# Cross-attention and routed experts: eight resident bias rows, and the first result plane asked for in steps

## Chip, cores and metric

The kernel runs on one core of one Trainium2 chip. The metric is the device time in microseconds of one execution; the number of a kernel is the median of its runs.

## What is computed

One layer of cross-attention on 1024 tokens (4 x 256) of width 512, and then a routed expert layer. The change lies in the second half:

```
x = x + cross_attention(layernorm(x), context, Wq, Wk, Wv, Wo)
y = layernorm(x)
logits = y @ W_gate + b_gate                     # 8 experts
top_idx = top_k(logits, 2)
y_all = relu(einsum('bsd,edh->bseh', y, W_e) + b_e)
x = x + mean over the two chosen experts of y_all
```

b_e has eight rows (one per expert) of 512 fp32 values.

## The kernel before

Everything is fp32. A matmul operand is split in a rounded high part and a rest, and each product is made of three passes (`split_product`). The first 1200 us are the queries, the keys and values and the attention; this change doesn't touch them. The function `output_and_routed_experts` does the rest. First come eight tiles of 128 tokens: output projection, residual sum, norm, routing. Each token's normed row is scattered by GpSimd to two places of `x_slots` in DRAM, sorted by expert, and VectorE works out a plan: which 128 rows each expert tile takes and which expert's weights and bias it needs (`bias_plan`, `row_plan`, `slot_plan`).

Then 23 expert tiles follow (`TILES`; tile 0 to 22, the first five, `EARLY_TILES`, planned early). The last of them hold no tokens if the routing needs fewer. One expert tile j goes through these hands:

- SyncE loads its 128 rows of 528 values (`load_rows`, L1329 and L1331) into a ring of three buffers. It first waits until tile j - 3 has been turned and its ids found (L1377, L1378).
- TensorE turns the rows (`turn`, L1836, four transposes); ScalarE rounds them (`round_x`, L1452); VectorE makes the rest (`split_x`, L1542). There are five such inputs (`XT`), before and after the change.
- TensorE multiplies (`expert_tile`, twelve matmuls, L30). After tile j it turns tile j + 2.
- VectorE adds the bias (`add_bias`, L1730) into z, two buffers. ScalarE takes the ReLU (`relu`, L1458) into r, three buffers, and so waits for the scatter of tile j - 3 (L1457).
- GpSimd finds the tokens' ids (`find_ids`, L1292, L1295) and scatters r into `chosen_dram` (`place_r`, L1300), 1024 rows of a first plane (the chosen expert with the lower number) and 1024 of a second. Its order is: scatter j, ids of j + 5.

The bias of tile j is fetched for each tile anew: `load_b` (L1263, L1264) reads the expert's number into a register of the issuing engine and asks for one row of 2 KB, broadcast to 128 partitions (256 KB). It has three buffers (`b_bc`).
VectorE's order in the catch-up is written out by hand: the weights of experts 4 to 7 are split (L1537), then split 5, additions 0 and 1, split 6, addition 2, and so on to addition 7, some arithmetic of the plan (`plan_finish`), and from tile 8 on addition j and split j + 2 in turn.

At the end SyncE reads from the plan how many scatters have to land before a plane is whole, waits for them (L1399) and asks for the plane in four quarters of 512 KB (L1402), first plane 0, then plane 1. VectorE adds each quarter to the residual x1 (L1768, eight additions, in that order), and SyncE and ScalarE store the four quarters of the result (L1405, L1521).

## Time and profile before

| | us |
|---|---|
| median of 3 runs | 1319.61 |
| lowest and highest | 1319.01, 1320.16 |
| the profiled execution | 1318.83 |
| its span, first to last instruction | 1317.0 |

The granted TensorE clock has a mean of 0.991 over the span. The page gives the busy time of each engine; a share of the whole span is an average over stages that differ, so the stretch of the expert tiles (from 1220 us) has to be read by itself. PE is TensorE, DVE is VectorE, ACT ScalarE, POOL GpSimd, SP SyncE; a q behind an engine's name is its instruction queue. In a timeline the bracket gives how long the engine was idle before the instruction and what released it.

### The profile page before, as it was taken

The page shows a single profiled execution, that of the slowest core. Times are in us where ns is not written, and L with a number is a line of the kernel's source. Part 1 is how long each engine was busy: PE and PEld are TensorE (multiplying, and loading weights), DVE is VectorE, ACT ScalarE, POOL GpSimd, SP SyncE. Part 2 cuts the span into 40 slices and gives each one's busy share as a digit, 9 for nine tenths or more (in the row PEclk, how much of TensorE's full clock was granted, in tenths as well). Part 3 has the DMA queues.
Part 4 walks back from the last instruction along what each step waited for, and adds up shares of the span by engine and source line. Part 5 has one row for each costly group of instructions (what it writes and reads, how often), then busy time and mean ns, then how long its engine had stood idle before and what let it go on. Part 6 is the DMA issues. An engine that isn't in the chain of part 4 may idle for free. (4 is left out here: it accounts for less than half of the span.)

```text
span 1317.0 us, 15934 instructions
## 1 busy us (share of the span) xinstructions
PE 1272.4 (97%) x5936; PEld 1026.2 (78%) x5936; DVE 900.4 (68%) x1371; ACT 703.3 (53%) x885; POOL 189.7 (14%) x182
## 2 busy tenths in 40 slices
PE   7999999999999999999999999999999999999994
PEld 5889877777898777778987777789877777787773
DVE  7217787684577877845778768457788776776645
ACT  4334556657544566576445665763456658631431
POOL 4230001001110010011100100120001000022353
PEclk9999999999999999999999999999999999999897
DMA  6730001121430021214300200221101004865588
GB/s 219 250 117 20 13 1 52 51 90 46 169 107 13 1 68 35 90 48 175 99 13 1 85 10 25 75 82 32 61 1 37 1 25 122 270 222 194 182 299 281
DMA packets 72668, 121.25 MB, mean 92 GB/s; under 512 B 10479, under 2 KB 33007, under 8 KB 72592
## 3 DMA queue, kind: packets, MB, share of 16 engines
q1 hardware_dynamic: 60432, 83.65, 20.0%
q0 software_dynamic: 9008, 30.56, 6.9%
q10 hardware_dynamic: 3152, 6.03, 1.3%
q8 instruction: 48, 0.79, 0.2%
q14 instruction: 28, 0.23, 0.1%
HBM read 92.62 MB, written 48.49 MB: 107 GB/s over the span
## 5 line engine op out<-in xcount | busy, mean ns | idle before, releaser
L790 DVE TENSOR_TENSOR work<-banks,work 128x1024 fp32r<-128x1024 f32 (+3 forms) x248 | 294.7, 1188 | 170.9 <-ACT banks L724 162.0
L723 ACT ACTIVATE work<-banks 128x1024 fp32r<-128x1024 f32 (+3 forms) x248 | 247.2, 997 | 271.3 <-PE banks L911 271.3
L770 DVE TENSOR_REDUCE a_m_part<-banks 128x1 f32<-128x512 f32 (+1 forms) x512 | 311.5, 635 | 45.3 <-PE banks L885 41.0
L919 PE MATMUL banks<-work,values_hi 128*97 128x512 f32 (+1 forms) x960 | 302.0, 396 | 0.0
L724 ACT ACTIVATE banks<-banks 128x1024 f32<-128x1024 f32 (+3 forms) x248 | 245.9, 992 | 0.0
L885 PE MATMUL banks<-a_kt_hi,a_q_hi 96*128 96x512 f32 (+1 forms) x512 | 193.0, 384 | 4.2 <-DVE a_m_part L770 4.2
L919 PEld LDWEIGHTS banks<-work,values_hi 128*97 128x97 f32 (+1 forms) x960 | 154.3, 163 | 53.7 <-ACT group_result L733 2.2
L909 PE MATMUL banks<-a_q_hi,a_kt_hi 97*128 97x512 f32 (+1 forms) x480 | 190.5, 397 | 2.4 <-DVE work L790 2.4
L910 PE MATMUL banks<-a_q_lo,a_kt_hi 96*128 96x512 f32 (+1 forms) x480 | 190.3, 396 | 0.0
L911 PE MATMUL banks<-a_q_hi,a_kt_lo 96*128 96x512 f32 (+1 forms) x480 | 189.1, 394 | 0.0
L919 PE MATMUL banks<-work,values_lo 128*97 128x512 f32 (+1 forms) x480 | 188.9, 394 | 0.0
L30 PE MATMUL banks<-wv_hi,work 128*128 128x384 f32 (+1 forms) x480 | 138.5, 337 | 0.0
L885 PEld LDWEIGHTS banks<-a_kt_hi,a_q_hi 96*128 96x128 f32 x512 | 96.0, 188 | 35.8 <-DVE a_m_part L770 17.0
L30 PE MATMUL banks<-work,wk_hi 128*128 128x384 f32 (+1 forms) x480 | 120.8, 330 | 1.6 <-DVEq L756 1.6
L558 POOL TENSOR_TENSOR a_q_lo<-queries_landing,a_q_hi 96x1024 fp32r<-96x1024 f32 x16 | 40.2, 2514 | 562.9 <-ACT a_q_hi L668 562.8
L909 PEld LDWEIGHTS banks<-a_q_hi,a_kt_hi 97*128 97x128 f32 (+1 forms) x480 | 88.4, 184 | 31.4 <-issue 4.1
L911 PEld LDWEIGHTS banks<-a_q_hi,a_kt_lo 96*128 96x128 f32 (+1 forms) x480 | 89.6, 187 | 22.7
L910 PEld LDWEIGHTS banks<-a_q_lo,a_kt_hi 96*128 96x128 f32 (+1 forms) x480 | 89.7, 187 | 21.5
L919 PEld LDWEIGHTS banks<-work,values_lo 128*97 128x97 f32 (+1 forms) x480 | 77.8, 162 | 33.5
L30 PEld LDWEIGHTS banks<-work,wk_hi 128*128 128x128 f32 x480 | 86.6, 188 | 4.2 <-DVEq L756 2.0
L705 ACT ACTIVATE a_kt_hi<-banks 96x384 fp32r<-96x384 f32 (+1 forms) x120 | 57.1, 476 | 61.1 <-PE banks L30 59.1
L30 PEld LDWEIGHTS banks<-wv_hi,work 128*128 128x128 f32 (+1 forms) x480 | 86.7, 185 | 1.3
(191 smaller groups left out, 1469.7 us busy)
## 6 DMA issues: line engine op xcount, KB each, us to landing
slot_rows<-empty_slots SPq DMA_DIRECT2D x8, 2112.0 KB, 12.5
landing<-context_t POOLq DMA_DIRECT2D x14, 768.0 KB, 7.9
queries_t<-queries_leaving SPq DMA_DIRECT2D x24, 256.0 KB, 3.9
queries_landing<-queries_t POOLq DMA_DIRECT2D x16, 384.0 KB, 3.8
sums_spread<-softmax_sums SPq DMA_DIRECT2D x16, 384.0 KB, 3.2
attended_t<-group_result SPq DMA_DIRECT2D x16, 384.0 KB, 3.4
values_lo<-attended_t SPq DMA_DIRECT2D x8, 768.0 KB, 5.6
e_xg<-slot_rows SPq DMA_DIRECT2D x21, 264.0 KB, 3.9
```

The costliest lines, as they stand in the source:

```text
L30: last = nc.tensor.matmul(out, stationary, moving, start=(n == 0), stop=(n == len(pairs) - 1))
L558: nc.gpsimd.tensor_tensor(q_lo[:, kv % 2, :], q_raw[:].rearrange("d g q -> d (g q)"), q_hi[0:HD, kv % 2, :], ALU.subtract).then_inc(q_spli ...
L705: nc.scalar.activation(kt_hi[dst, kv, s0:s0 + w], pr_ps[n % NB][src, 0:w], ACT.Copy).then_inc(pr_hi_done, 1)
L723: nc.scalar.activation(p_at(0, g)[0:m, cols], s_in[:, cols], ACT.Exp, scale=SCALE)
L724: nc.scalar.activation(s_in[:, cols], s_in[:, cols], ACT.Exp, scale=SCALE).then_inc(exp_done if whole else exp_half_done, 1)
L770: nc.vector.reduce_max(m_part[:, j, c:c + 1], m_ps[:, n % 2, 0:JOB_CHUNKS[c][1]], AX_X).then_inc(mm_reduced, 1)
L790: nc.vector.tensor_tensor(p_at(1, g)[0:m, cols], full[:, cols], p_at(0, g)[0:m, cols], ALU.subtract).then_inc(p_split if whole else p_half ...
L885: nc.tensor.matmul(m_ps[:, n % 2, 0:w], q_hi[0:HD, kv % 2, j * P:(j + 1) * P], kt_hi[0:HD, kv, s0:s0 + w], start=True, stop=True).then_inc ...
L909: nc.tensor.matmul(out, kt_hi[0:R, kv, keys], q_hi[0:R, kv % 2, cols], start=True, stop=False)
L910: nc.tensor.matmul(out, kt_hi[0:HD, kv, keys], q_lo[0:HD, kv % 2, cols], start=False, stop=False)
L911: return nc.tensor.matmul(out, kt_lo[0:HD, kv, keys], q_hi[0:HD, kv % 2, cols], start=False, stop=True)
L919: last = nc.tensor.matmul(o_ps[0:R, half, :], stationary, moving, start=(t == 0 and n == 0), stop=(t == NTL - 1 and n == 2))
```

## The change

- **Resident biases.** All eight rows stand in SBUF (`b_all`, 16 KB per partition, in the second half of `work`). SyncE loads rows 0 to 5 in one transfer where it used to issue the first three biases, and rows 6 and 7, whose place is taken by raw weights of expert 4 until these are split, behind the row transfer of tile 7. Addition 0 waits for both. `load_b` is gone, and with it all waits of SyncE for an addition. VectorE reads the expert's number into a register of its own ahead of each addition and adds the row of that number.
- **Buffers.** z moves to the place of `x2_raw`; two of the three r stand where two biases stood, the third in slot 0 of `xs`, so ReLU 2 waits once for the last scatter out of that slot.
- **Plane 0 in steps.** A quarter q of plane 0 with q of 2 or 3 is asked for when quarter q - 2 has landed. Plane 1 is asked for as before.

```diff
--- before.py
+++ after.py
@@ -1121,13 +1121,13 @@
         taken["work"] = places["work"]
         x1_all = at("work", "x1_all", [P, NT, D])
         assert taken["work"] <= places["work"] + HALF_WORK
-        r = at("work", "e_r", [P, RR, H])
-        z = at("work", "e_z", [P, 2, H])
-        b_work = at("work", "e_b_work", [P, H])
-        assert taken["work"] <= places["work"] + HALF_WORK + WO_PART
+        b_all = at("work", "e_b_all", [P, E, H])
+        B_EARLY = WO_PART // (4 * H)
+        assert taken["work"] <= places["work"] + 2 * HALF_WORK
         later_raw = [gap_raw[0][:], gap_raw[1][:], tail_raw[:, 0, :, :], tail_raw[:, 1, :, :],
                      keys_raw[:, 0, :, :], keys_raw[:, 1, :, :], work_raw[:, 0, :, :], work_raw[:, 1, :, :]]
 
+        z = nc.alloc_sbuf_tensor_at("e_z", [P, 2, H], F32, offset=places["landing"])
         x2_raw = at("landing", "x2_raw", [P, 2, NC, P])
         xg_ring = at("landing", "e_xg", [P, XG, ROW])
         shift = at("landing", "e_shift", [P, TILES])
@@ -1147,9 +1147,9 @@
         assert taken["landing"] <= places["work"]
         xt_hi = at("start", "e_xt_hi", [P, XT, NC, P], F32R)
         xt_lo = at("start", "e_xt_lo", [P, XT, NC, P], F32R)
-        b_start = at("start", "e_b_start", [P, 2, H])
+        r = at("start", "e_r", [P, RR - 1, H])
+        r_at = [r[:, 0, :], r[:, 1, :], xs[:, 0, 0:H]]
         assert taken["start"] <= places["landing"]
-        b_bc = [b_start[:, 0, :], b_start[:, 1, :], b_work[:]]
         chosen_rows = nc.alloc_sbuf_tensor_at("e_chosen_rows", [P, TOP_K, NT, H], F32, offset=places["weights"])
 
         wo_rest_hi, wo_rest_lo = [work[:, part, 0:2 * KP * D].rearrange("p (n k d) -> p n k d", n=2, k=KP) for part in (0, 1)]
@@ -1216,7 +1216,7 @@
         plan_step = sem("e_plan_step")
         planned = sem("e_planned")
         xg_loaded = [sem(f"e_xg_loaded{s}") for s in range(XG + 1)]
-        b_loaded = [sem(f"e_b_loaded{s}") for s in range(3)]
+        b_loaded = [sem(f"e_b_loaded{s}") for s in range(2)]
         xt_turned = sem("e_xt_turned")
         xt_hi_done = sem("e_xt_hi_done")
         xt_split = sem("e_xt_split")
@@ -1230,7 +1230,7 @@
         block = ctx.enter_context(nc.Block())
 
         AHEAD = 2
-        BIAS_LAG, X1_FROM = 3, 12
+        X1_FROM = 12
         LAG, CAUGHT_UP = 2, 8
         PLANNED = 13
         FINISHED = PLANNED + 6
@@ -1258,10 +1258,6 @@
             if j < EARLY_TILES:
                 return banks[:, (2, 3, 6, 7, 4)[j], :].rearrange("p (c t) -> p c t", c=NC)
             return x2_at[(j - EARLY_TILES) % 2]
-
-        def load_b(engine, j):
-            expert = engine.value_load(bias_plan[0:1, j:j + 1], min_val=0, max_val=E - 1)
-            engine.dma_start(b_bc[j % 3], be[bass.ds(expert, 1), :].squeeze(0).partition_broadcast(P)).then_inc(b_loaded[j % 3], 16)
 
         def rows_before(j):
 
@@ -1297,7 +1293,7 @@
             def place_r(j):
                 pool.wait_ge(r_done, j + 1)
                 pool.wait_ge(ids_step, 2 * (j + 1))
-                pool.indirect_dma_start(chosen_dram, bass.IndirectOffsetOnAxis(ap=ids[:, j:j + 1], axis=0), r[:, j % RR, :], None,
+                pool.indirect_dma_start(chosen_dram, bass.IndirectOffsetOnAxis(ap=ids[:, j:j + 1], axis=0), r_at[j % RR], None,
                                         bounds_check=TOP_K * T - 1, oob_is_err=False).then_inc(r_placed[j % RR], 16)
 
             nc.gpsimd.memset(xs[:, :, D:ROW], 0.0).then_inc(pads_set, 1)
@@ -1368,8 +1364,7 @@
                     sp.dma_start(o_dram.rearrange("(h d) t -> d h t", d=HD)[:, last_heads, last_q],
                                  o_sb[0:HD, :].rearrange("d (g q) -> d g q", g=G)).then_inc(o_stored, 16)
             sp.wait_ge(att_done, NT)
-            for j in range(3):
-                load_b(sp, j)
+            sp.dma_start(b_all[:, 0:B_EARLY, :], be[0:B_EARLY, :].partition_broadcast(P)).then_inc(b_loaded[0], 16)
             sp.wait_ge(planned, 1)
             for s in range(RING):
                 sp.wait_ge(rows_placed[s], 32 * len(range(s, NT, RING)))
@@ -1378,12 +1373,8 @@
                 sp.wait_ge(ids_step, 2 * (rows_before(j) + 1))
                 load_rows(j)
                 if j == EARLY_TILES + XG - 1:
-                    for n in range(3, j - BIAS_LAG + 1):
-                        sp.wait_ge(z_done, n - 2)
-                        load_b(sp, n)
-                if j >= EARLY_TILES + XG:
-                    sp.wait_ge(z_done, j - BIAS_LAG - 2)
-                    load_b(sp, j - BIAS_LAG)
+                    sp.wait_ge(later_split, CREDIT + 2)
+                    sp.dma_start(b_all[:, B_EARLY:E, :], be[B_EARLY:E, :].partition_broadcast(P)).then_inc(b_loaded[1], 16)
                 t = j - X1_FROM
                 if 0 <= t < NT:
                     if t == 0:
@@ -1398,6 +1389,8 @@
                 for s in range(RR):
                     sp.wait_ge(r_placed[s], placed[k][s])
                 for q in range(PAIRS):
+                    if k == 0 and q >= 2:
+                        sp.wait_ge(chosen_loaded[k][q - 2], 16)
                     tiles = slice(2 * q, 2 * q + 2)
                     sp.dma_start(chosen_rows[:, k, tiles, :], chosen_v[k][:, tiles, :]).then_inc(chosen_loaded[k][q], 16)
             for q in range(0, PAIRS, 2):
@@ -1453,9 +1446,11 @@
 
             def relu(j):
                 act.wait_ge(z_done, j + 1)
+                if j == RR - 1:
+                    act.wait_ge(rows_placed[0], 32 * len(range(0, NT, RING)))
                 if j >= RR:
                     act.wait_ge(r_placed[j % RR], 16 * (j // RR))
-                nc.scalar.activation(r[:, j % RR, :], z[:, j % 2, :], ACT.Relu, scale=1.0 / TOP_K).then_inc(r_done, 1)
+                nc.scalar.activation(r_at[j % RR], z[:, j % 2, :], ACT.Relu, scale=1.0 / TOP_K).then_inc(r_done, 1)
 
             act.sem_inc(later_split, CREDIT)
             round_wo(0)
@@ -1514,8 +1509,6 @@
                 if j + LAG < TILES:
                     round_x(j + LAG)
                 relu(j)
-                if TILES - 2 * BIAS_LAG <= j < TILES - BIAS_LAG:
-                    load_b(act, j + BIAS_LAG)
             for q in range(1, PAIRS, 2):
                 act.wait_ge(sum_step, PAIRS + q + 1)
                 act.dma_start(out_v[:, 2 * q:2 * q + 2, :], x1_all[:, 2 * q:2 * q + 2, :]).then_inc(out_stored[1], 16)
@@ -1723,11 +1716,17 @@
                 find_slots(i)
 
             def add_bias(j):
+                if j == 0:
+                    for loaded in b_loaded:
+                        dve.wait_ge(loaded, 16)
+                    dve.wait_ge(early_planned, 1)
+                    dve.wait_ge(planned, 1)
+                expert = dve.value_load(bias_plan[0:1, j:j + 1], min_val=0, max_val=E - 1)
                 dve.wait_ge(y_done, j + 1)
-                dve.wait_ge(b_loaded[j % 3], 16 * (j // 3 + 1))
                 if j >= 2:
                     dve.wait_ge(r_done, j - 1)
-                nc.vector.tensor_tensor(z[:, j % 2, :], ey_at[j % YB], b_bc[j % 3], ALU.add).then_inc(z_done, 1)
+                nc.vector.tensor_tensor(z[:, j % 2, :], ey_at[j % YB], b_all[:, bass.ds(expert, 1), :].squeeze(1), ALU.add
+                                        ).then_inc(z_done, 1)
 
             normalize(NT - 1)
             split_x(1)
```

## Rows read from the trace of the kernel before

**Rows 1.** Page, part 1: TensorE's busy time, share of the span, instructions.

```profile
PE 1272.4 (97%) x5936; PEld 1026.2 (78%) x5936; DVE 900.4 (68%) x1371; ACT 703.3 (53%) x885; POOL 189.7 (14%) x182
```

**Rows 2.** Table by stretches: stretch, length, busy us by engine, clock, DMA share, GB/s.

```profile
1244.00:1262.00 18.00, 14.85 (x70) 11.14 (x69) 7.60 (x16) 6.47 (x11) 11.49 (x21) 1.00 0.91 293
1262.00:1290.00 28.00, 28.00 (x141) 22.93 (x140) 11.80 (x18) 10.96 (x18) 14.50 (x26) 1.00 0.85 282
1299.00:1315.00 16.00, 1.48 (x7) 0.86 (x5) 10.49 (x9) 0.71 (x2) 2.77 (x2) 0.64 1.05 392
```

**Rows 3.** Timeline of PE, 1240 to 1262: start, us, [idle before, releaser].

```profile
1246.30 0.66 PE L1836 MATMUL banks<-identity_sb,e_xg 128*128 128x128 f32 x4 [1.29 <-DMA e_xg<-slot_rows]
...
1250.35 0.66 PE L1836 MATMUL banks<-identity_sb,e_xg 128*128 128x128 f32 x4 [0.59 <-DMA e_xg<-slot_rows]
...
1258.77 0.73 PE L30 MATMUL banks<-e_w,e_xt_hi 128*128 x2 [1.27 <-DVE e_xt_lo L1542]
```

**Rows 4.** Timeline of DVE, 1236 to 1262, the same columns.

```profile
1237.57 1.28 DVE L1730 TENSOR_TENSOR e_z<-banks,e_b_start 128x512 f32<-128x512 f32 x2
...
1251.03 0.69 DVE L1730 TENSOR_TENSOR e_z<-banks,e_b_start 128x512 f32<-128x512 f32 x1 [1.27 <-DMA e_b_start<-b_e]
...
1257.24 0.69 DVE L1730 TENSOR_TENSOR e_z<-banks,e_b_work 128x512 f32<-128x512 f32 x1 [1.50 <-DMA e_b_work<-b_e]
1257.85 0.68 DVE L1542 TENSOR_TENSOR e_xt_lo<-banks,e_xt_hi 128x512 fp32r<-128x512 f32 x1
```

**Rows 5.** Chain that ended last, in order of time: start, us, what.

```profile
1242.76 3.50 DMA e_xg<-slot_rows
...
1251.49 0.34 SPq L1264
```

**Rows 6.** Source line 1263, 1236 to 1262: duration ns min/median/max.

```profile
L1263 SPq TENSOR_LOAD <-e_bias_plan x9: 263/272/672, 1238.3 to 1260.7; - x9
L1263 SPq FUSED_REGOPS  x9: 152/152/152, 1238.6 to 1261.0; - x9
```

**Rows 7.** Chain that ended last, from 1296 on.

```profile
1296.81 5.31 DMA chosen_rows<-e_r,e_ids
...
1303.57 7.94 DMA e_chosen_rows<-chosen_rows
```

**Rows 8.** Source line 1405: the stores of the result.

```profile
DMA to landing us min/median/max: 3.8/4.0/4.1
```

**Rows 9.** Timeline of DVE, 1283 to 1317, columns as in rows 4.

```profile
1292.98 0.69 DVE L1730 TENSOR_TENSOR e_z<-banks,e_b_start 128x512 f32<-128x512 f32 x1 [3.22 <-DMA e_b_start<-b_e]
...
1300.52 0.69 DVE L1730 TENSOR_TENSOR e_z<-banks,e_b_start 128x512 f32<-128x512 f32 x1 [2.10 <-PE banks L30]
...
1306.08 3.93 DVE L1768 TENSOR_TENSOR x_all<-x_all,e_chosen_rows 128x1024 f32<-128x1024 f32 x3 [0.20 <-DMA e_chosen_rows<-chosen_rows]
```

**Rows 10.** Source line 1331 from 1245 to 1246: landing of tile 9's rows.

```profile
DMA to landing us min/median/max: 5.2/5.2/5.2
```

**Rows 11.** DMA issues from 1240 to 1300: count, size, median us to landing.

```profile
e_xg<-slot_rows SPq DMA_DIRECT2D x15, 264.0 KB, 4.7
...
chosen_rows<-e_r,e_ids POOLq DMA_INDIRECT x22, 5.4
```

**Rows 12.** Timeline of ACT, 1244 to 1256: ReLU of tile 6.

```profile
1251.90 0.63 ACT L1458 ACTIVATE e_r<-e_z 128x512 f32<-128x512 f32 x1 [1.49 <-DMA chosen_rows<-e_r,e_ids]
```

**Rows 13.** Source line 1402: plane 0's four quarters, then the second alone.

```profile
L1402 SPq DMA_DIRECT2D e_chosen_rows<-chosen_rows x4: 387/736/1373, 1295.0 to 1297.0; - x4
...
DMA to landing us min/median/max: 6.3/8.0/9.0
...
DMA to landing us min/median/max: 7.8/7.8/7.8
```

**Rows 14.** DMA queues from 1296 to 1299: packets, MB, share of 16 engines.

```profile
q10 hardware_dynamic: 98, 0.17, 22.2%
q1 hardware_dynamic: 68, 0.14, 20.4%
```

## Prediction

> **What bounds the kernel now.** I read the page first: TensorE is busy for 97% of the span [rows 1], so time can only come from places where it isn't, and from what runs after its last matmul. The table by stretches shows where those places are [rows 2]: none from 1262 to 1290 (28.00 us busy of 28), 3.15 us from 1244 to 1262, and a tail behind 1300 us in which TensorE has ended and the DMA engines stand at a busy share of 1.05 with 392 GB/s. The change touches only the expert part, so I read two stretches closely, the catch-up (1237 to 1262 us) and the tail (1290 to 1317 us).
>
> In the catch-up TensorE has three idle times [rows 3]: 1.29 us before tile 8 is turned, until its rows landed; 0.59 us before tile 9 is turned, for the same reason; 1.27 us before the product of tile 10, until VectorE had split its input. With the turns' own start-up they are 1.45, 0.75 and 1.5 us from the end of one matmul to the start of the next. The third is the telling one. The split (L1542, 1257.85) stands on VectorE behind the addition of bias 8 (1257.24), and that addition had waited 1.50 us for its bias row [rows 4]. An addition before it waited 1.27 us for its own. The row came so late for two reasons. SyncE issues it, and SyncE's own queue was the bound there: each bias is a register load (0.27 us), arithmetic (0.15) and an issue (0.34), with the steps between some 1.1 us, in turn with the row transfers, and the chain of waits runs through these instructions [rows 5, 6]; bias 8 went out at 1251.49, and the addition began 5.75 us later.
>
> In the tail the order is: tile 20's rows are scattered (issue 1296.81) and land after 5.31 us, at 1302.12; then the second plane is asked for, and its last quarter, issued at 1303.57, lands after 7.94 us; the last addition starts then, and a store of 4.0 us closes it [rows 7, 8]. Beside it stands a second chain of nearly the same length: VectorE's last bias addition starts at 1300.52, behind TensorE's last matmul, and then come eight additions of 1.22 us each, which start (3.93 - 1.22) / 2 = 1.36 us apart where nothing holds them [rows 9]. From 1301.21 (the end of the last bias addition) eight unheld starts would put the last one at 1301.21 + 7 x 1.36 = 1310.73; it starts when the last quarter lands, at 1303.57 + 7.94 = 1311.5. So all waits for the planes together cost 0.8 us, and that is the most that anything done to the planes can give while TensorE ends where it does.
>
> **The bias loads.** Removed are 23 transfers of 256 KB, each behind a register load; added are one of 1536 KB (six rows) and one of 512 KB (two rows). The DMA engines move 3.8 MB less, and SyncE is rid of some 1.1 us per tile. After it VectorE waits for no bias.
> First gap (tile 8's rows): they are asked for when GpSimd has found tile 5's ids, which stands behind the scatter of tile 0, which stands behind bias addition 0 at 1237.57 [rows 4]. No bias is in that chain, so this gap stays, apart from what a register load on VectorE adds (below) and a landing of 3.50 us that may shorten a little, since biases 3 and 4 are no longer in flight then [rows 5]. Taken: 0, between +0.4 and -0.4.
> Second gap: tile 9's rows were issued at 1245.13 behind bias 5, and landed after 5.2 us [rows 10]. With fewer transfers around I take some 4 us (between tile 8's 3.50 and the median of 4.7 [rows 5, 11]): landed at 1249.2, while TensorE ends tile 7 at 1249.6. Gap gone: -0.75.
> Third gap: without bias waits additions 5 and 6 are done by about 1249.8. ScalarE's ReLU of tile 6 at 1251.90 waited for the scatter of tile 3 in buffer 0 [rows 12]; scatters land after 5.4 us (median of this stretch, [rows 11]). If that stays, input 9 is split at 1253.1 as before, addition 7 and the 1.4 us of plan arithmetic end at 1255.7, addition 8 follows at 1255.8 instead of 1257.24, and input 10 is ready at 1257.1. If the scatter lands in 4.5 us, it is ready at 1256.4. TensorE, 0.75 us early by then, would want it at 1256.6. So -1.35 at the best and -0.65 at the worst beyond the second gap: together 1.4 to 2.1 us; I take 1.8, as the DMA engines do lose load. Behind 1262 TensorE has no gap, so this shift is carried to its last matmul whole, and nothing is added to it.
>
> **The register load on VectorE.** 23 times a load of 0.27 us and arithmetic of 0.15 us, with 0.2 us of steps between [rows 6]. SyncE's median is the nearest row; the longest seen (0.67 us) is the other end. On ScalarE such a load starts while the activation before it still runs. In the steady part it is free: per tile VectorE has two operations of 0.69 us in 3.24 us, the load falls into its wait for the matmul. It shows only where operations stand back to back, from 1236.97 on (split 5, additions 0 and 1): 0.0 to 0.4 us on addition 0, up to 0.8 on addition 1. What waits behind it there is ReLU 0, the scatter of tile 0 and so tile 8's rows: the +0.4 above. By the Trainium skill (DMA: Bandwidth & Descriptors, Latency and other measured facts) a tensor load has a floor of about 600 ns; SyncE's median of 0.27 us [rows 6] is below it, so the trace does not agree. With that floor the end above would be some 0.3 us later on addition 0.
>
> **Buffers and waits that move.** ReLU 2 waits for the last slot rows in buffer 0: SyncE passed the same wait before 1227, ten microseconds early. z in the landing area and r beside the inputs change addresses only. The large load goes out at 1215 where three small ones went (six rows against three, +0.8 MB, 2 us of DMA time at 392 GB/s); behind it on SyncE stand the slot-row waits that end at 1227, and tile 5's turn has 2.6 us to spare. The two-row load waits for expert 4's halves, done at 1227.7, is issued at 1230.5 and needed at 1237.6. Cost 0; if that cover failed, each microsecond would go into the first gap. ScalarE loses three bias issues; bias 19, which addition 19 waited for until 1292.98, 3.22 us in all, is there at once; tile 19's product ended at about 1291.2 (the last at 1300.5, less 2.8 us of tile 22 and two tiles of 3.24), so its scatter goes out some 1.5 us earlier [rows 9].
>
> **The steps of plane 0.** Quarters 2 and 3 are issued when 0 and 1 have landed. Queued behind these waits on SyncE are the second plane's waits and issues, then the stores. Before, the four quarters were issued from 1295.0 to 1297.0 and took 6.3 to 9.0 us to landing, the second one 7.8 [rows 13]. Yet from 1296 to 1299 the DMA engines spent only 22.2% of their time on ScalarE's queue (its last bias) and 20.4% on SyncE's [rows 14]. So the first part of these landings was start-up, which I put at 2.5 us, and a bias transfer in their way. In times of before, without the bias: quarters 0 and 1 asked for at 1294.6 and 1295.0 land at some 1299.4 and 1300.8 (1.35 us of data each at 392 GB/s); quarter 2 goes out at 1299.6 and lands at 1304.2 (the stores land in 4.0 us in the busy tail [rows 8], I add 0.6), quarter 3 at 1305.6, the second plane's at 1306.9, 1308.2, 1309.6 and 1310.9. VectorE wants quarter 2 at 1303.9 and the last at 1310.7. So its additions lose 0.3 us to the transfers where they lost 0.8: -0.5 in the tail, between -0.8 (no wait left) and +0.3 (a start-up of 2.5 us falls idle between quarters 1 and 2 and is not made good). Of these -0.5 the steps themselves give nothing: four quarters at once would land sooner.
> What speaks for steps is that a scatter in flight meets fewer reads. By the Trainium skill (DMA: Bandwidth & Descriptors, Queues, rings and completion order) each DMA engine goes round robin between the queues that have work, so GpSimd's scatter would get its turn however many quarters SyncE has queued. The row is tile 20's 5.31 us with four quarters queued, against a median of 5.4 before them [rows 7, 11]: the trace agrees, and by that rule the sum holds no gain from steps.
>
> **Sum.** Profiled execution 1318.83 us, span 1317.0. -1.8 (TensorE ends at 1298.7 instead of 1300.5), -0.5 (tail): 1316.5. The median of the runs lies 0.78 above the profiled execution: 1317.3. Bounds: -1.0 (both gaps give 1.4, first gap +0.4) and +0.3 in the tail make 1318.9; -2.5 and -0.8 make 1316.3.
>
> **Rivals.**
> Rival 1, more than that: the DMA engines' relief (20 biases are 5.2 MB of the 17 that 282 GB/s make from 1240 to 1300 [rows 2]) shortens every scatter and row transfer, tile 8's as well, and all three gaps shrink. The gaps hold 3.7 us, of which at most 2.7 can go; with 0.8 in the tail 3.5: 1315.7 to 1316.5. For it: rows took 4.7 us (median) where tile 8's, at lower load, took 3.50 [rows 5, 11]. Against: the first gap hangs on VectorE's split of the weights.
> Rival 2, a wait in place of the one removed: additions no longer wait for bias rows, but ReLU waits for scatters as it did (1.49 us at tile 6 [rows 12] is the row for it), round_x stands behind ReLU, and input 10 comes no earlier than 1258. Then only 0.5 of the third gap and perhaps the second goes, the value loads take 0.4 back: 1318.3 to 1319.8.
> Rival 3, slower: the steps hold SyncE. If under load the first two quarters still take 6.3 and 7.8 us, quarter 3 is issued at 1303.5, later than tile 20's landing at 1302.12, from which point on the wait decides: the second plane goes out 1.8 us late, and a start-up falls idle. Price 1.8 to 3 us; with little gained in the catch-up, 1321 to 1323. Against it: the two alone meet half the reads and no bias. The same page's fixed cost (Anatomy of one DMA: 2.0 us plus bytes over 436 GB/s) gives, as an estimate, 3.2 us for a quarter and so about 330 GB/s with two in flight; the 392 GB/s of four would not be reached, which speaks against the steps in the same way.
> Rival 4, the change doesn't do what it says: the 1536 KB load delays the last weights or tile 7's slot rows, and the first gap grows: 1319 to 1322.
>
> **Chances.** Forecast 0.50 (1316.3 to 1318.9), rival 1 0.16, rival 2 0.23, rival 3 0.08, rival 4 0.03. 0.2% is 2.6 us, about what a measurement of this kernel can tell from no change. Faster than 1317.0 are rival 1 and two fifths of the forecast, 0.36; slower than 1322.2 most of rival 3 and a part of 4, 0.08; the rest 0.56. The range from 1315.7 to 1320.3 leaves out rivals 3 and 4 and slivers of 1 and 2.
>
> **What would show it.** Right: no wait of an addition for a bias; tile 9's turn and tile 10's product without idle time, TensorE's last matmul at 1298 to 1299; tile 8's turn still waiting over 1 us; the eight plane additions 1.36 us apart but for one or two short waits; row and scatter landings nearer 4 than 5 us. Wrong: a register load of VectorE that ends later than the operation before it by more than 0.4 us; input 10 split after 1258 (rival 2); the wait ahead of the second plane ended by SyncE's own steps (rival 3); tile 5's turn with idle time (rival 4).

## The result and the profile after

The changed kernel takes 1315.41 us (median of 14 runs, 1313.74 to 1319.03), beside 1319.88 us (14 runs) of the kernel before. The ratio is 0.9966 (95% interval 0.9955 to 0.9977): 4.5 us faster, where 2.3 were forecast, and 0.3 us below the range's lower end of 1315.7.

The profiled execution has a span of 1313.9 us. First the page of the changed kernel (span, part 1 and the bytes), beside [rows 1]; the last line is the same one of the kernel before.

```profile
span 1313.9 us, 15889 instructions
PE 1271.3 (97%) x5936; PEld 1026.6 (78%) x5936; DVE 899.7 (68%) x1371; ACT 702.2 (53%) x885; POOL 189.5 (14%) x182
...
HBM read 88.69 MB, written 48.49 MB: 104 GB/s over the span
```

```profile
HBM read 92.62 MB, written 48.49 MB: 107 GB/s over the span
```

TensorE's work is the same, and 3.9 MB less are read. Spans of single executions can't be subtracted here: up to where the expert tiles begin both kernels do the same but for the first bias loads, and yet the first expert product starts anywhere between 1220.4 and 1225.8 us in the seventeen profiles of this study, with either kernel. One cause is seen in the granted clock. This is a profile of the changed kernel without steps: the timeline of PE, and then the table by stretches (its last numbers are clock, DMA share, GB/s):

```profile
894.12 0.50 PE L885 MATMUL banks<-a_kt_hi,a_q_hi 96*128 96x512 f32 x1 [1.81 <-DVE a_m_part L770]
```

```profile
895.00:900.00 5.00, 5.00 (x20) 4.82 (x19) 3.68 (x7) 0.49 (x1) 0.66 (x1) 0.66 0.45 132
900.00:905.00 5.00, 5.00 (x31) 5.00 (x30) 2.36 (x5) 1.70 (x4) 0.00 (x0) 1.00 0.00 0
```

A mean of 0.66 is a time at 1.2 GHz and one at 2.4; the first stretch holds 20 matmuls, the second 31. TensorE had idled 1.81 us shortly before. Two more profiles have such a place in the attention, the others have none. It isn't the only cause: the second profile of the changed kernel has none and still starts its first expert product at 1223.9. So I compare two lengths that begin later. The **catch-up and steady part** (first part, for short) runs from bias addition 0 to the end of TensorE's last matmul; the **tail** from there to the end of the span. Each is worked out from the timelines. From the first expert product to bias addition 0 all seventeen profiles take 16.9 to 17.3 us, so nothing of the change hides there.

| kernel, profile | addition 0 to last matmul | tail | sum |
|---|---|---|---|
| before | 62.9 | 16.6 | 79.5 |
| before, again | 61.5 | 17.2 | 78.7 |
| changed | 60.5 | 14.0 | 74.5 |
| changed, again | 60.4 | 14.0 | 74.4 |
| changed, third | 60.4 | 14.5 | 74.9 |

Some 2 us come from the first part and 2.5 to 3 from the tail. First the stretches of the changed kernel that answer to [rows 2], then TensorE's idle times (timeline of PE) that answer to [rows 3]:

```profile
1244.00:1262.00 18.00, 16.73 (x80) 12.93 (x79) 9.49 (x19) 7.05 (x14) 12.97 (x24) 1.00 0.75 233
1262.00:1286.00 24.00, 24.00 (x119) 19.61 (x118) 10.72 (x16) 8.92 (x16) 13.14 (x24) 1.00 0.67 207
1300.00:1313.00 13.00, 0.00 (x0) 0.00 (x0) 9.77 (x9) 0.63 (x1) 2.06 (x2) 0.67 0.88 317
```

```profile
1247.60 0.66 PE L1835 MATMUL banks<-identity_sb,e_xg 128*128 128x128 f32 x4 [1.05 <-DMA e_xg<-slot_rows]
...
1258.45 0.73 PE L30 MATMUL banks<-e_w,e_xt_hi 128*128 x2 [0.22 <-issue]
```

Tile 8's turn still waits for its rows (1.05 us, before 1.29). The wait ahead of tile 9's turn is gone, and of the 1.27 us ahead of tile 10's product 0.22 are left. In all TensorE is idle for 1.27 us of these 18, where it was for 3.15. The DMA engines' share in the steady part fell from 0.85 to 0.67, and with it the landings (DMA issues from 1240 to 1300, count, size, median; beside [rows 11], 4.7 and 5.4 us):

```profile
e_xg<-slot_rows SPq DMA_DIRECT2D x15, 264.0 KB, 3.2
...
chosen_rows<-e_r,e_ids POOLq DMA_INDIRECT x15, 4.2
chosen_rows<-o_xs,e_ids POOLq DMA_INDIRECT x7, 3.6
```

The timeline of DVE in the tail, beside [rows 9]:

```profile
1300.07 0.69 DVE L1728 TENSOR_TENSOR e_z<-banks,e_b_all 128x512 f32<-128x512 f32 x1 [2.11 <-PE banks L30]
1300.68 9.16 DVE L1767 TENSOR_TENSOR x_all<-x_all,e_chosen_rows 128x1024 f32<-128x1024 f32 x8
```

All eight additions run without a wait, in 9.16 us: they start (9.16 - 1.22) / 7 = 1.13 us apart. The prediction had 1.36 "where nothing holds them". Those 1.36 us of [rows 9] were not VectorE's pace but that of the transfers: 512 KB at 392 GB/s are 1.34 us. The trace of the kernel before shows it by itself. Its timeline of DVE, all eight additions:

```profile
1301.44 1.22 DVE L1768 TENSOR_TENSOR x_all<-x_all,e_chosen_rows 128x1024 f32<-128x1024 f32 x1 [0.23 <-DMA e_chosen_rows<-chosen_rows]
1303.29 2.58 DVE L1768 TENSOR_TENSOR x_all<-x_all,e_chosen_rows 128x1024 f32<-128x1024 f32 x2 [0.63 <-DMA e_chosen_rows<-chosen_rows]
1306.08 3.93 DVE L1768 TENSOR_TENSOR x_all<-x_all,e_chosen_rows 128x1024 f32<-128x1024 f32 x3 [0.20 <-DMA e_chosen_rows<-chosen_rows]
1310.21 2.56 DVE L1768 TENSOR_TENSOR x_all<-x_all,e_chosen_rows 128x1024 f32<-128x1024 f32 x2 [0.20 <-DMA e_chosen_rows<-chosen_rows]
```

Four of the eight have a wait in brackets. The other four waited 0.11 to 0.13 us each, too little for the list. If one takes the issue of each quarter and its time to landing, the first addition starts 0.09 us behind its quarter's landing and each of the seven others 0.02 or 0.03 us behind its own. Now the transfers are early. The four quarters of plane 0, then of plane 1 (line 1395: issues in ns, first and last start, time to landing):

```profile
L1395 SPq DMA_DIRECT2D e_chosen_rows<-chosen_rows x4: 359/373/463, 1289.3 to 1294.9; - x4
...
DMA to landing us min/median/max: 4.2/4.7/5.1
...
L1395 SPq DMA_DIRECT2D e_chosen_rows<-chosen_rows x4: 360/470/472, 1298.4 to 1299.8; - x4
...
DMA to landing us min/median/max: 3.7/5.9/8.0
```

Plane 0 is asked for 10.6 us ahead of the last matmul's end (1299.9), before 5.5 us ahead of it. The last quarter of plane 1 lands at 1307.8, 0.8 us before its addition starts at 1308.6. The wait behind which plane 0 stands ends, in both kernels, when the scatter of tile 17 has landed. Line 1300 of the kernel before, then line 1296 of the changed one, each for that scatter alone:

```profile
L1300 POOL DMA_INDIRECT chosen_rows<-e_r,e_ids x1: 1041/1041/1041, 1288.5 to 1288.5; - x1
...
DMA to landing us min/median/max: 6.4/6.4/6.4
```

```profile
L1296 POOL DMA_INDIRECT chosen_rows<-o_xs,e_ids x1: 1037/1037/1037, 1286.5 to 1286.5; - x1
...
DMA to landing us min/median/max: 2.7/2.7/2.7
```

It lands after 2.7 us instead of 6.4, and goes out 13.4 us ahead of the last matmul's end instead of 12.0. GpSimd is no longer behind there: it waits 0.88 us for the ReLU of tile 17 before this scatter, where before it waited for nothing that the profile shows.

The wait ahead of plane 1 has to be read again too. The prediction took the scatter of tile 20 from the chain of [rows 7] for the one that ends it (1296.81 + 5.31 = 1302.12). Line 1300 of the kernel before, the scatter of tile 19 and then that of tile 20:

```profile
L1300 POOL DMA_INDIRECT chosen_rows<-e_r,e_ids x1: 982/982/982, 1295.1 to 1295.1; - x1
...
DMA to landing us min/median/max: 7.0/7.0/7.0
...
L1300 POOL DMA_INDIRECT chosen_rows<-e_r,e_ids x1: 977/977/977, 1296.8 to 1296.8; - x1
...
DMA to landing us min/median/max: 6.0/6.0/6.0
```

Tile 20's scatter has landed whole only at 1302.8, and plane 1 was asked for at 1302.15. It is tile 19's, which went out at 1295.1 and landed at 1302.1 after 7.0 us, that plane 1 waited for.

### The profile page after: what moved, and what is told of

Same layout as the page of the kernel before. It is cut to its first block and busy times, and to the rows that moved or that the text cites. A ratio compares the mean times of both kernels' runs of the same rounds, so it can differ in the third digit from the quotient of the medians.

```text
span 1313.9 us, 15889 instructions
## 1 busy us (share of the span) xinstructions
PE 1271.3 (97%) x5936; PEld 1026.6 (78%) x5936; DVE 899.7 (68%) x1371; ACT 702.2 (53%) x885; POOL 189.5 (14%) x182
```

## The experiments

Theories after the result. For the gain: it is the lighter load of the DMA engines (M), or SyncE's shorter queue and the additions that no longer wait (Q). For the steps: they give nothing (A), or free the way for the scatters that plane 1 waits for (B). Each result below is the ratio to the kernel before with its 95% interval, and the two lengths of its profile.

**Without steps, three times** (one edit, taken off the changed kernel).

```diff
-                    if k == 0 and q >= 2:
-                        sp.wait_ge(chosen_loaded[k][q - 2], 16)
```

> The changed kernel without the steps: all four quarters of plane 0 are asked for at once. Theory A (the gain is the resident biases, the steps give nothing): within 0.8 us of the changed kernel (4.5 us faster than before); plane 1's last quarter still lands before VectorE wants it, the eight additions start 1.13 to 1.14 us apart, the scatter of tile 19 takes at most 1 us more than the 5.3 us it took with steps. Theory B (the steps keep the way free for the scatters that plane 1 waits for): tile 19's scatter takes 7 us or more, as in the kernel before (7.0), plane 1 is asked for 1.7 us or more later, and with 0.8 us of slack ahead of the last addition the end comes 1 to 2 us later.

> The changed kernel without the steps once more, on the same chip as the changed kernel. Theory B (steps keep the way free for tile 19's scatter): tail of 15.5 to 16.5 us again instead of 14.0, scatter of 7 us or more, and 1.5 to 2 us slower than the changed kernel in the runs. Theory A: the 2.0 us between the two profiles were chance, tail within 0.7 of 14.0.

> The changed kernel without the steps, a third time. From the two earlier profiles: 16.0 and 14.65 us behind the last matmul, scatter of tile 19 7.2 and 7.5 us. If that is what the steps are worth, 14.5 to 16.2 us again and 0.7 to 2.0 us slower than its partner. The runs have not shown it so far (0.9970 and 0.9961 against 0.9966 and 0.9962); if they don't this time either, the steps' worth is below 1 us in runs without a profile and stays unresolved.

Measured: 0.9970 (0.996 to 0.998), 0.9961 (0.9945 to 0.9976), 0.9961 (0.9947 to 0.9974). First part 60.2, 60.4, 60.2; tail 16.0, 14.7, 14.6. Only the first tail is as long as B has it; the other two lie within the 0.7 us that A allowed. The mechanism of B is there every time. The scatter of tile 19, for which plane 1 waits, meets four queued quarters and lands after 7.5, 7.2 and 7.2 us; with steps it took 5.3, 5.9 and 5.8. Its line in the first run without steps, and that of the additions (timeline of DVE):

```profile
L1296 POOL DMA_INDIRECT chosen_rows<-e_r,e_ids x1: 979/979/979, 1294.7 to 1294.7; - x1
...
DMA to landing us min/median/max: 7.5/7.5/7.5
```

```profile
1302.32 6.89 DVE L1765 TENSOR_TENSOR x_all<-x_all,e_chosen_rows 128x1024 f32<-128x1024 f32 x6
1310.71 2.56 DVE L1765 TENSOR_TENSOR x_all<-x_all,e_chosen_rows 128x1024 f32<-128x1024 f32 x2 [1.50 <-DMA e_chosen_rows<-chosen_rows]
```

Without steps plane 1 goes out 0.3 to 0.6 us behind the last matmul's end, with them 1.0 to 1.6 us ahead of it. The last two additions then wait, 1.50 us in the first profile and some 0.1 us in the other two. In the profiles the steps are worth 0.0 to 2.0 us, 0.9 on the mean of three each. The runs show no difference (0.9970, 0.9961, 0.9961 without; 0.9966, 0.9962, 0.9959 with). The steps' effect on the scatter is shown; what they bring in time is some 1 us at most and unresolved.

**The changed kernel and the kernel before again** (no edit), as controls.

> The kernel before once more, as a control. Ratio to itself within 0.1% of 1. Its first expert matmul may start up to 5 us earlier or later than the 1220.6 of the first profile, since the traces so far put it between 1220.4 and 1225.8, whatever the kernel. From bias addition 0 to TensorE's last matmul 62.9 us (within 0.7), behind that 16.6 us (within 0.7).

> The changed kernel once more. 4 to 5 us faster than before. From bias addition 0 to the last matmul 60.2 to 60.5 us, behind that 14.0 us, additions 1.13 to 1.14 us apart. Tile 19's scatter 4.8 to 5.3 us.

> The changed kernel a third time, as the partner of the next two on one chip. 0.9955 to 0.9970 of before; 60.2 to 60.6 us from bias addition 0 to the last matmul, 14.0 us behind it, tile 19's scatter 4.6 to 5.9 us.

Measured: 0.9999 (0.9982 to 1.0017), 0.9962 (0.9945 to 0.998), 0.9959 (0.9943 to 0.9975). The lengths stand in the table above. The kernel before varies more from profile to profile: its first part is 1.4 us shorter in the second, outside the 0.7 us that was expected. The third tail of the changed kernel is 0.5 us longer than expected.

**The steps alone**, added to the kernel before (the edit above).

> The kernel before with the steps alone, its biases loaded per tile as before. Theory A: within 1 us of before. In that kernel plane 0 is asked for only at 1295.0, so quarters 2 and 3 go out at about 1300 and 1301.5 and hold SyncE; additions lose what the scatters gain. Theory B: 1 to 2 us faster than before through an earlier plane 1. Rival 3 of the prediction: 1 to 3 us slower, the request of plane 1 stands behind quarter 3.

Measured: 1.0002 (0.9989 to 1.0014); 62.2 and 18.0 us. Theory A by the time, and part of rival 3 by the trace: plane 0 is asked for 6.4 us ahead of the last matmul's end, quarters 2 and 3 go out only at its end and 1.5 us behind it, and the fourth addition waits 1.78 us. SyncE asks for quarter 3 at 1304.71 and only then for plane 1, at 1305.18, though tile 19's scatter had landed at 1303.4. That is a delay of 1.8 us, the price that rival 3 had named. Where plane 0 is asked for late, the steps cost the tail about what they give.

The chain that ended last, from 1295 to 1306, then the timeline of DVE:

```profile
1304.71 0.36 SPq L1404
...
1305.18 0.41 SPq L1404
```

```profile
1303.82 2.35 DVE L1770 TENSOR_TENSOR x_all<-x_all,e_chosen_rows 128x1024 f32<-128x1024 f32 x2
1307.19 1.22 DVE L1770 TENSOR_TENSOR x_all<-x_all,e_chosen_rows 128x1024 f32<-128x1024 f32 x1 [1.01 <-DMA e_chosen_rows<-chosen_rows]
1310.19 1.23 DVE L1770 TENSOR_TENSOR x_all<-x_all,e_chosen_rows 128x1024 f32<-128x1024 f32 x1 [1.78 <-DMA e_chosen_rows<-chosen_rows]
```

**SyncE's stops put back** into the changed kernel, without transfers.

```diff
+                if j >= EARLY_TILES + XG:
+                    sp.wait_ge(z_done, j - 5)
+                    sp.value_load(bias_plan[0:1, j - 3:j - 2], min_val=0, max_val=E - 1)
```

(and the same for biases 3 and 4 behind tile 7's rows)

> The changed kernel with SyncE's old stops put back, without the transfers: per tile it again waits for addition j - 5 and loads the expert's number into a register, but moves nothing. Theory M (bytes): within 0.8 us of the changed kernel. Theory Q (queue): the row transfers of tiles 9 to 13 go out 0.5 to 2 us later and TensorE has its idle time ahead of tile 9 or 10 back, 1 to 2 us slower than the changed kernel.

Measured: 0.9964 (0.9949 to 0.998); 60.2 and 14.0 us. No loss. TensorE's idle times in that kernel's timeline of PE are those of the changed kernel: the one ahead of tile 8's turn, and none over 0.15 us ahead of tile 9's turn and tile 10's product. With light traffic, SyncE's waits and register loads are no part of the bound; the 0.34 us issues themselves are not in this run.

```profile
1245.62 0.66 PE L1842 MATMUL banks<-identity_sb,e_xg 128*128 128x128 f32 x4 [0.84 <-DMA e_xg<-slot_rows]
```

**Lighter transfers in the kernel before**, all stops and waits left in. Twice with 64 of the 512 columns to all 128 partitions, once with all columns to 16 partitions; both move 32 KB instead of 256 from tile 3 on. The rest of each buffer keeps an older tile's bias, so both kernels leave out most of the bias data.

```diff
+            cols = slice(0, H if j < 3 else H // 8)
+            engine.dma_start(b_bc[j % 3][:, cols], be[bass.ds(expert, 1), cols]...
```

```diff
+            n = P if j < 3 else 16
+            engine.dma_start(b_bc[j % 3][0:n, :], be[...].partition_broadcast(n))...
```

> The kernel before, but from tile 3 on each bias transfer moves only 64 of the 512 columns (32 KB instead of 256 KB), so the other columns keep an older tile's bias: the issues on SyncE and ScalarE, the register loads and all waits stay, 4.6 MB of transfer go. Theory M (the bytes did it: with a lighter load every landing shortens, plane 0 can be asked for some 5 us earlier and the additions run at VectorE's own pace): 3 to 4.5 us faster than before, row landings near 3 us and scatters near 3 to 4 us instead of 4.7 and 5.4, additions 1.14 us apart. Theory Q (SyncE's queue and the additions' waits for their bias did it): at most 1.5 us faster, plane 0 asked for no earlier than 1293 us on this kernel's scale.

> The kernel before with bias transfers of 64 columns once more. The first time its profile was 3.7 us shorter than that of before from bias addition 0 on, but its runs only 1.1 us, while 16 full rows gave 3.6 us and more than 4 us. If bytes are the cause, both are alike: 3 to 4.5 us faster. If 128 short rows cost nearly what 128 full ones do in an execution without a profile: 0 to 1.5 us faster again.

> The kernel before, but from tile 3 on each bias transfer goes to 16 partitions instead of 128 (32 KB as in the run with 64 columns, but in 16 rows of 2 KB instead of 128 rows of 256 bytes); the other partitions keep an older tile's bias. Issues, register loads and waits stay. If a transfer costs by its rows: DMA share from 1262 to 1286 near 0.67 as in the changed kernel (0.79 with 128 short rows), scatter median 4.0 us or less (4.5 there), plane 0 asked for 10 us ahead of the last matmul (8.8 there), tail 14.5 to 16 us. If it costs by bytes: the same as with 64 columns, 0.79 and 4.5. Time: 3.0 to 4.5 us faster than before by the first, 1 to 3.5 by the second.

Measured with 64 columns: 0.9989 (0.9978 to 1.0001) and 0.9976 (0.996 to 0.9992); 60.2 and 61.2 us, tails 15.6 and 18.0. With 16 partitions: 0.9958 (0.9941 to 0.9976); 59.7 and 16.2 us. By their times the first run with 64 columns fell where theory Q had it (at most 1.5 us faster), the second where M had it. With 16 partitions the kernel before is as fast as the changed one in the runs (0.9962 for the changed kernel beside it). Its biases are still loaded per tile and waited for. All three first parts are shorter than the 61.5 to 62.9 us of the kernel before. So theory M holds for the first part: it was the load on the DMA engines that made the landings long. The issues from 1240 to 1300 in the run with 16 partitions:

```profile
e_xg<-slot_rows SPq DMA_DIRECT2D x15, 264.0 KB, 3.4
...
chosen_rows<-e_r,e_ids POOLq DMA_INDIRECT x22, 3.9
```

The tail is another matter. Plane 0 is asked for early in all three, 8.8, 8.2 and 9.5 us ahead of the last matmul's end, and yet the tails are 15.6, 18.0 and 16.2 us. These kernels have no steps: tile 19's scatter takes 7.8, 9.4 and 7.4 us, plane 1 is asked for 1.0, 3.0 and 0.5 us behind the last matmul's end, and the additions wait for it. An early plane 0 alone doesn't bring the changed kernel's tail of 14.0 to 14.5 us.

The same 32 KB in 128 rows gave less (scatter median 4.5 in the first profile, and 1 to 3 us instead of 4 or more). The table's DMA share from 1262 to 1286 was 0.79 with 64 columns and 0.78 with 16 partitions, and doesn't tell them apart as I expected. That the number of rows in a broadcast counts more than its bytes is suggested by three runs, of which one pair of intervals still overlaps.

**Plane 0 asked for late** in the changed kernel.

```diff
+                if k == 0:
+                    sp.wait_ge(z_done, TILES - 2)
```

> The changed kernel, but plane 0 is asked for only when addition 20 is done, some 5 us later than it does by itself and where the kernel before did (5.5 us ahead of the last matmul). Theory T (the tail's gain comes from the early request of plane 0, which the lighter load made possible): the span behind the last matmul is 15.5 to 17 us instead of 14.0, additions 1.3 us or more apart on the mean, 1.5 to 3 us slower than the changed kernel. Theory L (the lighter load inside the tail is enough, the hour of the request does not matter): 14.7 us or less, within 0.8 us of the changed kernel.

Measured: 0.998 (0.9966 to 0.9994), some 2 us slower than the changed kernel; 60.3 and 16.2 us. Theory T: the tail's gain comes from the early request. The tail is nearly that of the kernel before, though no bias is moved in it:

```profile
1301.74 3.49 DVE L1769 TENSOR_TENSOR x_all<-x_all,e_chosen_rows 128x1024 f32<-128x1024 f32 x3
1306.29 1.23 DVE L1769 TENSOR_TENSOR x_all<-x_all,e_chosen_rows 128x1024 f32<-128x1024 f32 x1 [1.06 <-DMA e_chosen_rows<-chosen_rows]
1307.67 2.57 DVE L1769 TENSOR_TENSOR x_all<-x_all,e_chosen_rows 128x1024 f32<-128x1024 f32 x2 [0.16 <-DMA e_chosen_rows<-chosen_rows]
1310.42 2.56 DVE L1769 TENSOR_TENSOR x_all<-x_all,e_chosen_rows 128x1024 f32<-128x1024 f32 x2 [0.19 <-DMA e_chosen_rows<-chosen_rows]
```

From the fourth addition on they start 1.37 us apart: the transfers' pace again. The steps are still in this kernel, and they hold back quarters 2 and 3 and with them plane 1, which is asked for 0.2 us behind the last matmul's end. How much of the loss is the late plane 0 by itself isn't shown; a late request without steps wasn't run. This run also gives the scatter's third value. Tile 19's went out 1.7 us before the first quarter was asked for:

```profile
L1296 POOL DMA_INDIRECT chosen_rows<-e_r,e_ids x1: 979/979/979, 1294.1 to 1294.1; - x1
...
DMA to landing us min/median/max: 2.7/2.7/2.7
```

**VectorE's register loads taken out** (each addition takes a fixed row).

```diff
-                expert = dve.value_load(bias_plan[0:1, j:j + 1], min_val=0, max_val=E - 1)
-                ... b_all[:, bass.ds(expert, 1), :].squeeze(1) ...
+                ... b_all[:, j * E // TILES, :] ...
```

> The changed kernel without VectorE's register loads: addition j takes row 8j/23 of the biases instead of the planned one, so some tokens get a wrong bias. If the loads cost what the trace shows beside them (0.2 us on each of the additions 2, 3 and 7, nothing on 0 and 1): within 0.6 us of the changed kernel, bias addition 0 to the last matmul 59.9 to 60.4 us, tail 14.0. If loads of a register are a real price on the chain to tile 8's rows, 1 us or more faster.

Measured: 0.9939 (0.992 to 0.9957), six runs; 59.6 and 13.9 us. This kernel leaves out the right choice of the bias row. In the profile the loads cost 0.8 us in the first part and 0.1 in the tail. By the ratios they cost some 3 us (0.9939 beside 0.9962), which was the other branch of the expectation, but the intervals overlap and the changed kernel wasn't run beside these six. So 0.9 us is what the profile shows, and that the price is higher stays open. The loads hide on additions 0 and 1: in the changed kernel these two start at 1239.43 and 1240.03, as close as before, for the first load ran from 1238.2 on, beside the splitting of the weights. Additions 2, 3 and 7 pay 0.2 us each, the time by which they start later behind the split ahead of them (0.8 us behind its start instead of 0.6), and additions 5 and 6 pay 0.6 and 0.4. The kernel with 16 partitions, which has no register load on VectorE either, has the same first part (59.7). SyncE's 0.27 us was a good stand-in for the load's usual length (line 1724, ns), though the longest took 943 ns:

```profile
L1724 DVEq TENSOR_LOAD <-e_bias_plan x11: 299/308/943, 1238.2 to 1258.9; - x11
```

**One addition early, two additions early.**

```diff
             for j in range(CAUGHT_UP, TILES):
+                if j == TILES - 1:
+                    dve.wait_ge(x1_loaded, 16 * NT)
+                    add_plane(0, 0)
                 add_bias(j)
```

> The changed kernel with the first addition of plane 0 moved on VectorE ahead of the last bias addition, into its wait of 2.1 us. If VectorE's eight additions are the tail (theory now): seven of them remain behind the last matmul, tail 13.0 to 13.3 us where the transfers keep up, 0.5 to 1.0 us faster than the changed kernel; plane 1's last quarter lands 7.5 to 7.9 us after the last matmul, so at least half of the 1.13 us comes. If the transfers are the tail: 13.8 to 14.2 us, no gain.

> As the kernel with one early addition, but two: quarter 0 of plane 0 is added ahead of bias addition 21, quarter 1 ahead of 22. Six additions remain behind the last matmul, VectorE alone would need 12 us; plane 1's last quarter landed 7.4 to 7.9 us after the last matmul so far, from which 1.2 us of addition and 4 us of store make 12.7 to 13.2 us. So the transfers are the tail now: 12.6 to 13.3 us, at most 0.4 us faster than with one early addition; 1 to 1.6 us faster than the changed kernel.

Measured: 0.995 (0.9934 to 0.9966), 60.3 and 13.0 us; and 0.9951 (0.9935 to 0.9968), 60.3 and 13.4 us. With one addition moved into VectorE's wait for the last matmul, seven run on without a stop behind it; a second brings nothing, since then they wait for plane 1 (0.70 us at the longest). Both have the best ratios of the kernels that leave nothing out, about 1 us under the changed kernel by the profile, but the intervals overlap with its own. They are tied to these inputs: the early addition waits for plane 0, which here is whole by tile 17; a routing that still needs the last tiles for plane 0 would have VectorE wait for itself.

The timeline of DVE with one early addition:

```profile
1300.19 1.22 DVE L1761 TENSOR_TENSOR x_all<-x_all,e_chosen_rows 128x1024 f32<-128x1024 f32 x1
1302.38 0.69 DVE L1728 TENSOR_TENSOR e_z<-banks,e_b_all 128x512 f32<-128x512 f32 x1 [0.97 <-PE banks L30]
1302.98 8.03 DVE L1761 TENSOR_TENSOR x_all<-x_all,e_chosen_rows 128x1024 f32<-128x1024 f32 x7
```

## Why the prediction missed

- **The tail's bound, wrong. This is the step that failed.** The sentence "that is the most that anything done to the planes can give", with 0.8 us, rested on eight additions that start 1.36 us apart where nothing holds them. VectorE's own distance is 1.13 us; 1.36 was that of the transfers, and every one of those additions had been held by its own quarter. Seven distances make 1.6 us that the bound left out. With the 0.8 that is 2.4 us, and by so much sooner does the last addition now start (8.7 us behind the last matmul instead of 11.1). The whole tail lost 2.6 us in the first pair of profiles, where the prediction had 0.5.
- **Plane 0's request, wrong.** The prediction has it at 1294.6, 0.4 us earlier, and names no scatter for it. It waits for tile 17's, which had landed after 6.4 us and now takes 2.7. The prediction priced shorter landings in the catch-up and not here. The request came 5.1 us earlier against the last matmul. The run with plane 0 asked for late has 2.2 us more in its tail; how much of that is the request alone is not shown, as the steps held plane 1 back too. That the early request alone isn't enough is shown by the lighter kernels of before, which ask for plane 1 behind the last matmul.
- **The steps.** That "the steps themselves give nothing" holds for the time as far as the runs can tell. The reason given was wrong. By the Trainium skill (DMA: Bandwidth & Descriptors, Queues, rings and completion order) a queue gets its turn packet by packet, and the prediction took from it that the scatter's landing doesn't depend on how much SyncE has queued. Tile 19's scatter took 2.7 us with no quarter in flight when it went out, 5.3 to 5.9 with two, 7.2 to 7.5 with four: the trace doesn't agree with that reading. The row that seemed to agree, 5.31 us with four quarters queued, was misread. The scatter that ended that wait was tile 19's and took 7.0 us, and tile 20's took 6.0; both are above the median of 5.4.
- **The catch-up, size right, mechanism half right.** Forecast 1.8 us, between 1.0 and 2.5; 62.9 us became 60.5, or 61.5 became 60.4 if the second profiles are taken: 1.1 to 2.4. Gaps two and three went, but for 0.2 us, and the first stayed, as told. But "SyncE's own queue was the bound" was wrong, as the run with its stops put back shows, and so was the weight given to the additions' waits: with transfers to 16 partitions all waits are in place and the gain is there.
- **The register load** was put at 0 to 0.4 us on addition 0; it was 0 there, and 0.8 us over the first part in the profile. The sum had nothing for it beyond the first gap.
- **What held.** The 1536 KB load delayed nothing (tile 5's turn has no idle time). ReLU 2 didn't wait for slot rows. Tile 19's scatter goes out 1.5 us earlier against the last matmul, as told.
- **Rivals.** Rival 1 named the right mechanism (the relief of the DMA engines, 0.16) and still stopped at 3.5 us, as its tail had the same 0.8. Rival 2, with 0.23, didn't come: ReLU's waits for scatters in the catch-up shrank from 4.3 to 2.6 us in all. Rival 3's mechanism shows in the kernel with the steps alone, and not beside resident biases, where plane 0 is asked for early enough. The 3.2 us for a quarter that stand there as an estimate were too little: the first quarter of a plane landed after 3.6 us or more in every profile. The lower end of the range was the sum of two bounds, one of them false.

## What to carry to other kernels

Before an interval between instructions is called an engine's own pace, compare it with the time that one of the transfers it consumes takes at the rate of that stretch, and compare each start with the landing of its own transfer; here waits of 0.11 to 0.13 us stood in no bracket and looked like no wait. Where many small periodic transfers are taken off the DMA engines, price the shorter landing at every wait for a transfer, those at the end above all. Name the transfer that ends each wait, and check that it has landed whole by then; the chain named one that landed 0.7 us too late. And where bulk loads are queued ahead of a transfer on which the next request depends, expect that transfer to land late even if it stands in another queue: here GpSimd's scatter took 7.2 to 7.5 us behind four of SyncE's reads.

## What was not expected of the hardware

- The landing of one indirect scatter of GpSimd (256 KB) against the reads of 512 KB that SyncE has in flight when it goes out: 2.7 us with none (one profile), 5.3 to 5.9 with two (three profiles of the changed kernel; 4.6 to 6.0 in four more with steps), 7.2 to 7.5 with four (three profiles).
- A broadcast of 32 KB to 128 partitions in rows of 256 bytes, in place of 256 KB, brought 1 to 3 us; 32 KB to 16 partitions in rows of 2 KB brought 4 or more.
- Seventeen profiles put the first expert product between 1220.4 and 1225.8 us. Three of them have a time at 1.2 GHz inside the attention: in the one shown 20 matmuls in 5 us where 31 go otherwise, after TensorE had idled 1.81 us.
